# First layer of a four-layer FFN chain: one pipeline of 32 steps in place of four pipelines of 8

## The diff under test

The activations' high part gets a second place, used in turn by chunk, and the low part is written over `yT` itself, chunk by chunk. ScalarE rounds the next chunk at piece 3 of the current one, VectorE takes its low part at piece 5. TensorE no longer does a chunk's last two down products before the next chunk: they come after the gate and up products of pieces 0 and 1 of the next chunk. Because of that `dve_residual` moves from the chunk's start to the head of piece 2, `pe_adapter` to piece 2, and `dve_adapter` to the head of piece 3. The slots of the hidden buffers turn by the running step (`step + m`), not by the piece. The index work stays where it was, at the tail of its pieces.

```diff
+        yhigh0 = [yhigh, rounded("yhigh0", "mid", 4160, [KD, CH])]
+        ylow0 = rounded("ylow0", "yT", 0, [KD, T])
...
+            def act_y(c):
+                act.wait_ge(s["gu_done"], max(c, 1))
+                nc.scalar.activation(yhigh0[c % 2], yT[:, :, c * CH:(c + 1) * CH], ACT.Copy).then_inc(s["ycur_ready"], 1)
+
+            act_y(0)
             for tc in range(NCH):
-                act.wait_ge(s["gu_done"], tc + 1)
-                nc.scalar.activation(yhigh, yT[:, :, tc * CH:(tc + 1) * CH], ACT.Copy).then_inc(s["ycur_ready"], 1)
                 for m in range(M0 + 1):
+                    if m == 3 and tc + 1 < NCH:
+                        act_y(tc + 1)
...
+            dve_y(0)
             for tc in range(NCH):
-                dve.wait_ge(s["ycur_ready"], tc + 1)
-                nc.vector.tensor_tensor(ylow1, yT[:, :, tc * CH:(tc + 1) * CH], yhigh, ALU.subtract).then_inc(s["ylow_ready"], 1)
-                if tc == 1:
-                    dve.wait_ge(s["x"], 16)
-                if tc >= 1:
-                    dve_residual(dve, tc - 1, 0)
                 for m in range(M0):
+                    if m == 2 and tc >= 1:
+                        if tc == 1:
+                            dve.wait_ge(s["x"], 16)
+                        dve_residual(dve, tc - 1, 0)
+                    if m == 3 and tc >= 1:
+                        dve_adapter(dve, tc - 1)
+                    if m == 5 and tc + 1 < NCH:
+                        dve_y(tc + 1)
...
-                    if tc >= 1 and m == 1:
-                        dve_adapter(dve, tc - 1)
...
                 for m in range(M0):
-                    if m >= 2:
+                    if tc * M0 + m >= 2:
                         pe.wait_ge(s["hfull_ready"], tc * M0 + (m - 1))
-                    pe_gate_up(m, P, *parts0, yhigh, ylow1)
+                    pe_gate_up(m, P, *parts0, yhigh0[tc % 2], ylow0[:, :, tc * CH:(tc + 1) * CH])
...
                         pe_down(pe, m - 2, P, l0_down2, tc * M0, M0 - 1, hidh, hidl0)
+                    elif tc >= 1:
+                        pe_down(pe, M0 + m - 2, P, l0_down2, (tc - 1) * M0, M0 - 1, hidh, hidl0)
...
-                    if tc >= 1 and m == 1:
+                    if tc >= 1 and m == 2:
                         pe_adapter(pe, tc - 1)
...
-                for m in (M0 - 2, M0 - 1):
-                    pe_down(pe, m, P, l0_down2, tc * M0, M0 - 1, hidh, hidl0)
+            for m in (M0 - 2, M0 - 1):
+                pe_down(pe, m, P, l0_down2, (NCH - 1) * M0, M0 - 1, hidh, hidl0)
```

More of the change, by code:

```diff
@@ L299, in build @@
         yhigh = rounded("yhigh", "ycur", 0, [KD, CH])
-        ylow1 = rounded("ylow1", "mid", 4160, [KD, CH])
+        yhigh0 = [yhigh, rounded("yhigh0", "mid", 4160, [KD, CH])]
+        ylow0 = rounded("ylow0", "yT", 0, [KD, T])
         yhigh3 = [yhigh, rounded("yhigh3", "big", 10496, [KD, CH])]
@@ L454, in pe_down @@
                 last = split_matmul(ps[:, 6 + d, :], [x[0:w, m, cols] for x in down],
-                                    (high[m % SLOTS][0:w, :], low[0:w, m % SLOTS, :]), m == 0, m == last_m)
+                                    (high[(step + m) % SLOTS][0:w, :], low[0:w, (step + m) % SLOTS, :]),
+                                    m == 0, m == last_m)
             if m == last_m:
@@ L461, in act_high @@
             act.wait_ge(s["hfull_ready"], step + m + 1)
-            nc.scalar.activation(high[m % SLOTS][0:w, :], silu[0:w, m % SLOTS, :], ACT.Copy)\
+            slot = (step + m) % SLOTS
+            nc.scalar.activation(high[slot][0:w, :], silu[0:w, slot, :], ACT.Copy)\
                 .then_inc(s["hhigh_ready"], 1)
@@ L467, in dve_low @@
             dve.wait_ge(s["hhigh_ready"], step + m + 1)
-            nc.vector.tensor_tensor(low[0:w, m % SLOTS, :], silu[0:w, m % SLOTS, :], high[m % SLOTS][0:w, :],
+            slot = (step + m) % SLOTS
+            nc.vector.tensor_tensor(low[0:w, slot, :], silu[0:w, slot, :], high[slot][0:w, :],
                                     ALU.subtract).then_inc(s["hid_ready"], 1)
@@ L473, in act_silu @@
             act.wait_ge(s["gu_ready"], step + m + 1)
-            nc.scalar.activation(silu[0:w, m % SLOTS, :], ps[0:w, m % 2, :], ACT.Silu).then_inc(s["silu_ready"], 1)
+            nc.scalar.activation(silu[0:w, (step + m) % SLOTS, :], ps[0:w, m % 2, :], ACT.Silu).then_inc(s["silu_ready"], 1)
         def dve_residual(dve, tc, acc0):
@@ L1433, in token_rows, with dve_y @@
                 nc.vector.tensor_copy(rest[0:B, 4450:4482].bitcast(I32), eqt[0:B, 0:S]).then_inc(s["index"], 1)
-            for tc in range(NCH):
-                dve.wait_ge(s["ycur_ready"], tc + 1)
-                nc.vector.tensor_tensor(ylow1, yT[:, :, tc * CH:(tc + 1) * CH], yhigh, ALU.subtract).then_inc(s["ylow_ready"], 1)
-                if tc == 1:
-                    dve.wait_ge(s["x"], 16)
-                if tc >= 1:
-                    dve_residual(dve, tc - 1, 0)
-                for m in range(M0):
+            def dve_y(c):
+                dve.wait_ge(s["ycur_ready"], c + 1)
+                cols = slice(c * CH, (c + 1) * CH)
+                nc.vector.tensor_tensor(ylow0[:, :, cols], yT[:, :, cols], yhigh0[c % 2], ALU.subtract)\
+                    .then_inc(s["ylow_ready"], 1)
+            dve_y(0)
+            for tc in range(NCH):
+                for m in range(M0):
+                    if m == 2 and tc >= 1:
[6 more added lines that the diff above has]
+                        dve_y(tc + 1)
                     if tc >= 1 and m in (4, 5):
@@ L1448, in _ @@
                     dve.wait_ge(s["silu_ready"], tc * M0 + (m + 1))
-                    nc.vector.tensor_tensor(silu[:, m % SLOTS, :], silu[:, m % SLOTS, :], ps[:, 2 + m % 2, :], ALU.mult)\
+                    row = silu[:, (tc * M0 + m) % SLOTS, :]
+                    nc.vector.tensor_tensor(row, row, ps[:, 2 + m % 2, :], ALU.mult)\
                         .then_inc(s["hfull_ready"], 1)
                     dve_low(dve, m, P, tc * M0, hidh, hidl0)
-                    if tc >= 1 and m == 1:
-                        dve_adapter(dve, tc - 1)
                     if tc >= 1 and m == 6:
@@ L1745, in shared_steps @@
                 for m, w in enumerate(pieces(FS)):
-                    row = silu[0:w, m % SLOTS, :]
+                    row = silu[0:w, (step + m) % SLOTS, :]
                     dve.wait_ge(s["silu_ready"], step + m + 1)
```

## The computation

```python
# layer 0: a 32x32 matrix per batch, then SwiGLU with a Hadamard transform
y      = einsum('bct,bcd->bdt', x, weights[conditions])
hidden = silu(y @ W1.T) * (y @ W3.T)            # 1024 wide
hidden = fwht(hidden)                           # folded into W2 by the kernel
x      = x + hidden @ W2.T
# layer 1: adapters per batch, then a mixture of 32 experts, top 4
h      = x @ W.T + (x @ A_b.T) @ B_b.T * s_b
x      = x + moe(h, top_k=4, experts=32)
```

## The kernel as it stood

| what | value |
|---|---|
| measured, median (lowest to highest) | 1157.97 us (1153.66 to 1159.29) |
| the profiled execution, its own time | 1160.81 us |
| its span | 1159.0 us |
| busy in the span: PE, DVE, ACT, POOL | 931.5, 577.0, 374.3, 350.0 us |
| stretch 82.3 to 120.0 us: PE busy, granted clock | 37.67 of 37.70 us, 1.00 |
| stretch 120.0 to 160.0 us: PE busy, granted clock | 34.63 of 40.00 us, 0.91 |
| stretch 160.0 to 200.0 us: PE busy, granted clock | 36.50 of 40.00 us, 0.96 |
| mean of one, in ns: silu L474, high part L462, low part L468 | 596, 628, 691 |

### Profiler output for the unedited kernel

How to read it: one execution, slowest core, us unless ns; L and a number is a source line. 1 busy time by engine, 2 the same in 40 slices (tenths; PEclk the granted TensorE clock), 3 DMA queues, 4 the chain that set the end, 5 groups by cost and what they waited for, 6 DMA issues and landing times.

```text
span 1159.0 us, 18374 instructions
## 1 busy us (share of the span) xinstructions
PE 931.5 (80%) x5423; PEld 715.7 (62%) x5423; DVE 577.0 (50%) x1672; ACT 374.3 (32%) x1034; POOL 350.0 (30%) x386
## 2 busy tenths in 40 slices
PE   2899899721999996971497878978789898999986
PEld 1677677511788886741475656756555675777775
DVE  4567676330577651673372853727515444444323
ACT  2234342221344440221271633716315323222210
POOL 7000506343466661233313313220004600434000
PEclk9799899955999998985596986969879998999998
DMA  9033104577555535632776665430211301332221
GB/s 337 9 146 73 67 9 141 219 184 220 179 153 152 156 115 173 183 83 63 154 172 111 144 139 123 87 75 0 100 38 63 129 29 37 102 99 72 73 91 54
DMA packets 71575, 132.02 MB, mean 114 GB/s; under 512 B 19840, under 2 KB 54105, under 8 KB 69167
## 3 DMA queue, kind: packets, MB, share of 16 engines
q1 hardware_dynamic: 48399, 75.49, 21.8%
q0 software_dynamic: 20800, 53.52, 17.5%
q10 hardware_dynamic: 2304, 2.13, 0.6%
HBM read 87.39 MB, written 43.30 MB: 113 GB/s over the span
## 4 chain that ended last, share of the span: by engine, by line
PE 39%; DVE 6%; ACT 4%; DMA 2%; issue 2%; SPq 0%; POOL 0%; DVEq 0%; POOLq 0%; ACTq 0%
PE ps L437 8%; PE ps L649 4%; PE ps L1972 3%; PE ps L667 3%; PE ps L2038 2%; PE ps L2043 2%; PE ps L1994 2%; PE ps L2112 2%; PE ps L2071 1%; PE ps L2013 1%; PE ps L2028 1%; DMA early<-early 1%; PE ps L1981 1%; PE ps L1983 1%; PE ps L1969 1%
## 5 line engine op out<-in xcount | busy, mean ns | idle before, releaser
L733 POOL DMA_INDIRECT sent_d<-mid,slot_i x88 | 92.0, 1046 | 138.5 <-DVE mid L568 92.8
L724 POOL DMA_INDIRECT back_d<-early,mid x95 | 94.0, 990 | 73.0 <-issue 44.0
L695 DVE TENSOR_TENSOR early<-early,ps 128x96 f32<-128x96 f32 (+1 forms) x134 | 37.2, 278 | 127.6 <-ACT early L683 105.5
L667 PE MATMUL ps<-early 96*128 (+1 forms) x346 | 97.5, 382 | 0.0
L678 ACT ACTIVATE early<-ps 128x256 f32<-128x256 f32 x134 | 51.2, 383 | 120.2 <-PE ps L639 119.6
L649 PE MATMUL ps<-big,early 128*128 x380 | 88.5, 357 | 0.7 <-ACT early L678 0.4
L468 DVE TENSOR_TENSOR hidl<-work,hidh 128x512 fp32r<-128x512 f32 (+1 forms) x56 | 38.7, 691 | 100.1 <-ACT hidh L462 100.1
L474 ACT ACTIVATE work<-ps 128x512 f32<-128x512 f32 (+1 forms) x56 | 33.4, 596 | 151.5 <-PE ps L437 151.5
L639 PE MATMUL ps<-late,mid 128*128 128x128 f32 x268 | 52.9, 280 | 28.9 <-DMA mid<-sent_d 28.9
L724 POOL DMA_INDIRECT back_d<-big,mid x39 | 38.3, 983 | 110.6 <-DVE big L708 106.4
L649 PEld LDWEIGHTS ps<-big,early 128*128 128x128 f32 x380 | 61.7, 196 | 9.3 <-issue 3.9
(11 more groups left out here) (385 smaller groups left out, 2216.6 us busy)
## 6 DMA issues: line engine op xcount, KB each, us to landing
mid<-sent_d SPq DMA_DIRECT2D x134, 130.0 KB
big<-back_d SPq DMA_DIRECT2D x16, 512.0 KB
early<-back_d SPq DMA_DIRECT2D x16, 256.0 KB, 3.0
sent_d<-big SPq DMA_DIRECT2D x26, 130.0 KB
big<-in_gate SPq DMA_DIRECT2D x1, 3072.0 KB, 11.6
big<-in_up SPq DMA_DIRECT2D x1, 3072.0 KB, 17.9
early<-early SPq DMA_DIRECT2D x32, 96.0 KB
big<-big SPq DMA_DIRECT2D x32, 96.0 KB
```

Of the source, the lines that this page charges most:

```text
L667: last = nc.tensor.matmul(ps[:, 6 + j % 2, 0:D], L.hTb[j % 2][0:f1 - f0, h * P:(h + 1) * P], L.down[0:f1 - f0, h, bass.ds(owners[j] * D, D ...
L695: nc.vector.tensor_tensor(L.hb[j % 2], L.sgb[j % 2], ps[:, 2 + j % 2, F:2 * F], ALU.mult)\
L724: nc.gpsimd.indirect_dma_start(out=back_d, out_offset=bass.IndirectOffsetOnAxis(ap=xblk[b % XRING][:, D:D + 1].bitcast(I32), axis=0), in_= ...
L733: nc.gpsimd.indirect_dma_start(out=sent_d, out_offset=bass.IndirectOffsetOnAxis(ap=L.slot_i[:, i:i + 1], axis=0), in_=L.rows[c][:, t, n, : ...
```

## Measured

Slower: a run takes 0.55% more time than it did.

The changed kernel takes 1164.14 us (median of 10 runs, 1162.77 to 1167.06) where the kernel before takes 1158.06 us (10 runs, 1153.66 to 1161.78). The ratio is 1.0055, with a 95% interval of 1.004 to 1.0071: slower, by about 6 us. The profiled execution took 1164.76 us, its span is 1163.0 us; PE is busy for 925.9 us of it, DVE for 576.6, at nearly the same clock (0.885, and 0.883 before). The same number of matmuls is done (5423); the difference is in waits.

The account below looks back on a forecast made before the run. TensorE was taken to pace the first layer; of 8.6 us of idleness and perhaps 3 us of clock, most returns as waits for the addition to x, leaving about 2.5 us. Predicted: 1155.5 us, range 1148 to 1161.

Parts of the forecast that it names:

- the waits come back in another place: At piece 2 of chunks 1 to 3, TensorE waits for VectorE's addition to x: about 1.1, 5.3 and 3.3 us.
- the slow matmuls behind the moved wait: TensorE's matmuls behind chunk 2's 5.3 us wait for the addition, expected slow again; no separate size given.
- the next matmuls start 1 to 2 us earlier at chunks 2 and 3: TensorE in the first layer, after the moved waits: the gain that remains, about 2.5 us in all.
- The strongest case that it gave for a loss: Pieces 2 to 4: VectorE queueing opens further waits, 5 us or more lost, near 1164 us; slower by over 0.5%: 0.13.

## Review

### Why the prediction was wrong

It forecast 1155.5 us (1148 to 1161), a small gain; measured were 1164.14 us. One step of it was right, one term was mis-sized, and one effect was missing: that effect is the step that failed. The prediction put nothing for what the earlier index work sets off, the two weight loads that now run into GpSimd's sends.

The main cause. The change moves VectorE's index work some 4.6 us earlier (its last instruction starts at 190.92 us and not at 195.48), and SyncE issues two weight loads of 3 MB behind that work. Before, they were issued at 197.97 us, after GpSimd's last indirect send of chunk 1 had landed (197.31). After, they were issued from 193.43 us on, ahead of the last three sends. The last send then took 10.9 us from issue to landing in place of 2.5, ScalarE waited for it for 12.72 us before it could overwrite the row buffer that the sends read, TensorE waited 7.48 us for ScalarE and ran at half clock behind that (0.50 in 208 to 212 us), and GpSimd's next sends began 9.6 us later, of which the experts' phase gave some back. With the change in place and only these loads held until the sends had landed, the kernel took 1157.15 us, against 1157.71 for the kernel before beside it and 1164.14 for the change. With the old pipeline and a 3 MB copy, which nobody needs, put beside the same sends, it took 1166.59 us. These two runs show the cause: the time returns when only the loads are moved, and it is lost without the change when a large transfer is put beside the sends.

Right: that the waits come back in another place. The prediction put the addition to x behind VectorE's pieces 0 and 1 and the index work and gave waits of 1.1, 5.3 and 3.3 us at piece 2 of the three later chunks. Measured were 0.97, 5.09 and 3.22 us. With the loads held and the index work moved behind the addition they fell to 0, 1.52 and 1.54 us, and the kernel took 1153.38 us. One reading in that step was off: it set the first of these waits against 0.8 us in the kernel before, whose trace has no wait of even 0.1 us where chunk 1 begins.

Mis-sized: the slow matmuls behind the moved wait. The prediction named them, and still let "the next matmuls start 1 to 2 us earlier at chunks 2 and 3: about 2.5 us in all." They did not. Piece 3 of chunks 2 and 3 started at 142.88 and 189.70 us before, and at 143.20 and 189.61 us after, with chunk 0 begun at 39.60 and 39.70. Between the moved wait and piece 3 stand a down product and the adapter's products. They took 5.35 us in chunk 2 (137.85 to 143.20) and 4.15 us in chunk 3 (185.46 to 189.61). In the run with the index work moved, where TensorE kept its full clock, they took 2.81 us. Their first matmul, and the first of piece 3, in chunk 3 of that run:

```profile
176.84 0.50 PE L438 MATMUL ps<-hidh,l_downh 128*128 128x512 f32 x1 [1.54 <-DVE xT L484]
...
179.65 0.79 PE L438 MATMUL ps<-yhigh,l_high 128*128 128x512 f32 x1
```

And the first matmul of piece 3 in chunk 2 of the changed kernel:

```profile
143.20 1.21 PE L438 MATMUL ps<-yhigh,l_high 128*128 128x512 f32 x1
```

With 2.81 us in both chunks piece 3 would have started 2.3 and 1.5 us earlier than before, as an estimate from these rows; the half clock took this back. How much it takes differs between traces: with the loads held the same matmuls of chunk 3 took 5.36 us, and the sends of chunk 2 began 1.3 us later than before, counted from the first gate matmul (220.62 - 39.22 against 219.69 - 39.60). Granted clock of TensorE before, around its 5.23 us wait (start and end of the stretch and its length; busy time and count of PE, PEld (weight loads), DVE, ACT and POOL; clock; DMA share; GB/s):

```profile
126.00:128.00 2.00, 0.00 (x0) 0.00 (x0) 1.79 (x7) 0.00 (x0) 1.39 (x3) 0.67 0.19 67
128.00:130.00 2.00, 0.56 (x1) 0.50 (x2) 1.97 (x4) 0.00 (x0) 1.70 (x2) 0.50 0.37 133
130.00:132.00 2.00, 2.00 (x6) 1.58 (x5) 0.58 (x1) 0.00 (x0) 1.39 (x3) 0.50 0.19 67
132.00:134.00 2.00, 2.00 (x7) 1.53 (x7) 0.00 (x0) 0.00 (x0) 1.70 (x2) 0.63 0.38 133
134.00:136.00 2.00, 2.00 (x10) 1.63 (x9) 0.69 (x1) 0.88 (x2) 1.39 (x3) 1.00 0.25 92
```

And after, around its 5.09 us wait:

```profile
134.00:136.00 2.00, 0.00 (x0) 0.00 (x0) 1.27 (x3) 0.76 (x2) 1.70 (x2) 1.00 0.26 92
136.00:138.00 2.00, 0.15 (x1) 0.15 (x1) 2.00 (x4) 1.30 (x2) 1.57 (x2) 0.80 0.30 108
138.00:140.00 2.00, 2.00 (x5) 1.61 (x6) 1.30 (x3) 0.63 (x1) 1.52 (x2) 0.50 0.36 129
140.00:142.00 2.00, 2.00 (x4) 1.05 (x4) 2.00 (x1) 0.00 (x0) 1.58 (x2) 0.50 0.23 79
142.00:144.00 2.00, 2.00 (x4) 0.69 (x3) 1.87 (x4) 0.00 (x0) 1.50 (x2) 0.50 0.33 121
144.00:146.00 2.00, 2.00 (x10) 1.65 (x9) 1.46 (x4) 0.00 (x0) 1.41 (x2) 0.99 0.22 79
```

Before, TensorE resumed at 129.44 us and had its full clock (2.4 GHz) again from about 133.5 us (up to there its matmuls start 0.43 us apart, behind it 0.23); after, it resumed at 137.85 and stayed at half (1.2 GHz) until 144. The products of the adapter fell into that stretch and took 3.60 us in place of 1.88.

Missing: who waits for the index work to end. The prediction looked at what TensorE would wait for on VectorE, and at GpSimd's sends only from their start, their release by VectorE's last routing step. It did not ask which transfers the earlier index work sets off, nor what was in flight then. The trace of the kernel before has the rows: ScalarE's wait for the landing of these sends was 0.41 us, and the loads were issued 0.66 us behind it (197.31 and 197.97), so the two were only just apart. The strongest case that it gave for a loss, 1164 us, was close in time but not in mechanism: it had further waits in pieces 2 to 4 from work that queues on VectorE. The new wait in piece 4 was for ScalarE and, behind it, for the landing of the sends, not for VectorE; with the loads held those pieces had no wait beyond the one for the addition.

### What to carry to other kernels

When a change brings an engine's work forward, list what is released at its end, transfers above all, and look up what will be in flight at the new time. Small transfers, whose landing another engine waits for, can share the DMA engines with large loads that have time to spare (these weights were first used near 285 us in the kernel before and were issued near 198). Then tie the large loads to the landing of the small ones, not to whatever event happens to free their destination. And a wait moved from one operand to another is no gain: ask where in the later engine's queue the releasing instruction stands, here behind two pieces and 3.8 us of index work.

### What the runs showed that was not expected

- Two transfers that share the engines take turns by packets of very unequal size: 45 packets with 0.12 MB beside 46 with 1.13 MB in 3 us. The last of three sends, of about 130 KB each, therefore landed only at 207.66 us, 14.2 us after the first of the two loads was issued; the second load landed at about 213.1 us. The Trainium skill, "DMA: Bandwidth & Descriptors", section on issuing engines, says that transfers issued by different engines run on the same 16 DMA engines and interleave; the trace agrees.
- In the run with the extra copy, the DMA share had fallen to 0.36 in 198 to 200 us and 0.07 in 202 to 204 us, and still the last send had landed only at 204.01 us, 10.7 us after its issue. In 194 to 198 us the copy's packets were of about 65 KB (1.44 MB in 22), and the sends moved 0.08 MB. In 198 to 202 us the sends moved 0.36 MB, nearly all of the last three. So they were held up until the copy was almost through; why they were then that slow at so low a share stays open.
- Behind a wait of about 5 us, TensorE's slow busy stretch was 4 us long in one place (129.44 to about 133.5) and 6 us in another (137.85 to 144). In the first the clock had fallen while the engine was still waiting (0.67 in 126 to 128 us), in the second only at the end of the wait (1.00 in 134 to 136, 0.80 in 136 to 138).
- Of the 9.6 us by which the sends of chunk 2 were late, the experts' phase gave back 3.3 us by its last result block. Why was not tried.
